# x loaded by halves, biases as rows for TensorE, block bounds on VectorE, every unit scaled by GpSimd, new orders

### What does this kernel compute?

```python
def fp4_quant_dequant(x):
    xb = x.reshape(shape[:-1] + (shape[-1] // 16, 16))
    scale = jnp.maximum(jnp.max(jnp.abs(xb), axis=-1, keepdims=True) / 6.0, 1e-12)
    xn = xb / scale
    idx = jnp.searchsorted(_MID, jnp.abs(xn))
    return (_GRID[idx] * jnp.sign(xn) * scale).reshape(shape)

def fp4_linear(x, w):
    return jnp.einsum('bsk,nk->bsn', fp4_quant_dequant(x), fp4_quant_dequant(w))
...
q = split(ln(x) @ w_q.T + b_q); k = split(ctx @ w_k.T + b_k); v = split(ctx @ w_v.T + b_v)
x = x + softmax(q @ k.T / sqrt(32)) @ v @ w_o.T + b_o
n = ln(x)
h = silu(fp4_linear(n, w_gate)) * fp4_linear(n, w_up)
x = x + fp4_linear(h, w_down)
```

### Which lines change?

- x arrives as two blocks, each contiguous in memory, the second half ahead of the first weight unit; wk comes one weight unit later, wv ahead of wq.
- b_v and b_o are no longer spread over the partitions and added by VectorE and GpSimd. Each is loaded into rows 0, 32 and 64 of one tile, split there into three bf16 parts (ScalarE and VectorE), and added by one product with a tile of ones that opens each accumulation. b_k and b_q come as rows and are turned by TensorE.
- The two activations per unit that made the bounds are one tensor_scalar of VectorE; it and the reciprocal run on 65 (or 33) columns laid out as 5 (3) rows of 13 (11).
- The five weight units and two h units that VectorE scaled are scaled by GpSimd.
- The orders of all engines, of the PSUM banks and of the buffers are new throughout. The down products take chunks 0, 4, 2, 3, 1, 5; the last weight unit (16) is scaled, halved and turned at the end, with h unit 5.

The diff, cut: the other order lists, which hold the same calls in new order, are left out.

```diff
+BIAS_ROWS = 65
...
-    "add_bias": (3, 1, 2, 0),
...
-    "h_times_scale": (0, 4, 2, 5),
-    "h_times_scale_from": (1, 3),
...
-    "w_high": (0, 1, 2, 3, 8, 4, 7, 5, 10, 9, 6, 16, 13, 14, 15, 12, 11),
-    "w_low": (0, 1, 3, 2, 8, 4, 7, 5, 10, 9, 6, 16, 13, 14, 15, 12, 11),
-    "w_times_scale": (1, 0, 3, 4, 7, 10, 9, 6, 16, 13, 15, 12),
-    "w_times_scale_from": (2, 8, 5, 14, 11),
+    "w_high": (1, 0, 2, 3, 5, 4, 8, 10, 7, 9, 6, 13, 15, 12, 14, 11, 16),
+    "w_low": (1, 2, 3, 0, 5, 8, 4, 10, 7, 9, 6, 13, 15, 12, 11, 14, 16),
+    "w_times_scale": (1, 0, 2, 3, 5, 4, 8, 10, 7, 9, 6, 13, 15, 12, 11, 14, 16),
...
-SCALED_BY_DVE = {("w", 2), ("w", 5), ("w", 8), ("w", 11), ("w", 14), ("h", 1), ("h", 3)}
...
+ODD_ROWS = {65: 5, 33: 3}
...
-def block_bounds(nc, act, u, n, floor):
-
-    nth_bound = u.nth("bound", n)
-    act.wait_ge(u.amax_done, u.nth("maxima", n))
-    nc.scalar.activation(u.rec[n], u.amax[n], ACT.Relu, bias=floor[:, 0:1], scale=SIXTH_UP).then_inc(u.div_done, 1)
-    act.wait_ge(u.div_done, 2 * nth_bound - 1)
-    nc.scalar.activation(u.rec[n], u.rec[n], ACT.Identity, bias=floor[:, 1:2], scale=1.0).then_inc(u.div_done, 1)
+def block_inverses(nc, dve, u, n):
+
+    nth_inverse, columns = u.nth("inverse", n), u.amax[n].shape[1] + 1
+    rows = ODD_ROWS[columns]
+    between = u.bounds[:, 0:rows, 0:columns // rows]
+    dve.wait_ge(u.amax_done, u.nth("maxima", n))
+    need(dve, u.rec_done, nth_inverse - 1)
+    nc.vector.tensor_scalar(between, u.amax_odd[n], SIXTH_UP, FLOOR, ALU.mult, ALU.max).then_inc(u.div_done, 1)
+    dve.wait_ge(u.div_done, nth_inverse)
+    nc.vector.reciprocal(u.rec_odd[n].rearrange("p (r c) -> p r c", r=rows), between).then_inc(u.rec_done, 1)
 
 
 def block_factors(nc, act, u, n):
 
     nth_factor = u.nth("factors", n)
-    act.wait_ge(u.amax_done, u.nth("maxima", n))
-    act.wait_ge(u.div_done, 2 * u.nth("bound", n))
+    act.wait_ge(u.rec_done, u.nth("inverse", n))
...
-def block_inverses(nc, dve, u, n):
-    dve.wait_ge(u.div_done, 2 * u.nth("bound", n))
-    nc.vector.reciprocal(u.rec[n], u.rec[n]).then_inc(u.rec_done, 1)
...
-def times_scale_from(nc, dve, u, n, sq):
-    dve.wait_ge(u.rounded, u.nth("rounded", n))
-    nc.vector.tensor_tensor(blocks(u.values[n]), blocks(sq), per_block(u.amax[n]), ALU.mult) \
-        .then_inc(u.scaled_dve, 1)
...
-        bv = dnT[0:CTX, 2 * KC, :]
...
+        b_rows, bk = sb("b_rows", [2 * GROUPS, P]), sb("bk", [P, GROUPS])
+        bias = sb("bias", [BIAS_ROWS, 2 * D])
+        bias_parts, ones = sb("bias_parts", [BIAS_ROWS, 2 * D], BF16), sb("ones", [BIAS_ROWS, P], BF16)
...
-            amax, rec = [sb(f"{kind}_{n}", [P, sum(counts)]) for n in ("amax", "rec")]
+
+            amax, rec = [sb(f"{kind}_{n}", [P, len(values), max(counts) + 1]) for n in ("amax", "rec")]
+            bounds = sb(f"{kind}_bounds", [P, ODD_ROWS[max(counts) + 1], (max(counts) + 1) // ODD_ROWS[max(counts) + 1] + 1])
...
-                sp.dma_start(x_res[:, 2 * n:2 * n + 2, :], by_partition(x)[:, 2 * n:2 * n + 2, :]).then_inc(ld_x[n], 16)
+                sp.dma_start(x_res[:, 2 * n:2 * n + 2, :], x[n].rearrange("p (e d) -> p e d", d=D)).then_inc(ld_x[n], 16)
...
-            def load_bv():
-                sp.dma_start(bv, b_v.partition_broadcast(CTX)).then_inc(ld_bv, 16)
-
-            def load_bo():
-                sp.dma_start(bo[:, :], b_o.partition_broadcast(P)).then_inc(ld_bo, 16)
+            def load_bias():
+
+                sp.wait_ge(bias_zero, 1)
+                sp.dma_start(bias[0:BIAS_ROWS:32, 0:D], b_v.partition_broadcast(3)).then_inc(ld_bv, 16)
+                sp.dma_start(bias[0:BIAS_ROWS:32, D:2 * D], b_o.partition_broadcast(3)).then_inc(ld_bo, 16)
...
+            load_x(1)
             load_u(0)
-            load_x(1)
+            load_bias()
             load_u(1)
+            load_x(0)
+            load_u(2)
+            load_wk()
             load_ctx()
-            load_x(0)
-            load_wk()
-            load_u(2)
             load_u(3)
-            load_bo()
+            load_wv()
             load_wq()
-            load_bv()
+            load_u(8)
             load_u(4)
-            load_u(9)
-            load_wv()
-            load_u(8)
-            load_u(10)
             load_u(5)
...
+            def ones_rows():
+                nc.gpsimd.memset(bias[:, :], 0.0).then_inc(bias_zero, 1)
+                nc.gpsimd.memset(ones[:, :], 0.0).then_inc(ones_ready, 1)
+                for n, row in enumerate(range(0, BIAS_ROWS, 32)):
+                    pool.wait_ge(ones_ready, n + 1)
+                    nc.gpsimd.memset(ones[row:row + 1, :], 1.0).then_inc(ones_ready, 1)
+                pool.wait_ge(ones_ready, 4)
+
+            def amax_zeros():
+                for t in (w_amax, y_amax, h_amax):
+                    nc.gpsimd.memset(t[:, :, :], 0.0).then_inc(amax_zero, 1)
...
-            def add_bias(e):
-                pool.wait_ge(ld_bo, 16)
-                pool.wait_ge(xn_ready, nth("x_layernorm", e))
-                nc.gpsimd.tensor_tensor(x_res[:, e, :], x_res[:, e, :], bo[:, :], ALU.add).then_inc(xb_ready, 1)
...
             w_low(13)
-            w_times_scale(12)
-            w_low(14)
+            w_low(15)
+            w_times_scale(11)
+            w_times_scale(14)
             h_over_scale(0)
-            w_low(15)
             w_low(12)
             h_over_scale(4)
             w_low(11)
             h_times_scale(0)
+            h_over_scale(2)
+            h_low(0)
+            w_low(14)
+            h_times_scale(4)
+            h_times_scale(2)
+            h_low(4)
+            h_over_scale(3)
+            h_low(2)
             h_over_scale(1)
-            h_low(0)
-            h_times_scale(4)
-            h_over_scale(2)
-            h_low(4)
+            h_times_scale(3)
+            h_low(3)
+            h_times_scale(1)
+            h_over_scale(5)
             h_low(1)
-            h_times_scale(2)
-            h_over_scale(5)
-            h_over_scale(3)
             h_times_scale(5)
-            h_low(2)
-            h_low(3)
+            w_times_scale(16)
+            w_low(16)
             h_low(5)
...
+            def turn_biases():
+
+                pe.wait_ge(ld_b, 32)
+                nc.tensor.transpose(sc[:, 1, 0:2 * GROUPS], b_rows[:, :], ident[0:2 * GROUPS, 0:2 * GROUPS]) \
+                    .then_inc(b_turned, 1)
+
             def product_v():
+                pe.wait_ge(bq_ready, 2)
                 pe.wait_ge(ld_ctx, 16)
                 pe.wait_ge(ld_wv, 16)
+                pe.wait_ge(bias_step, 5)
+                pe.wait_ge(ones_ready, 4)
+                nc.tensor.matmul(v_ps, ones[:, 0:CTX], bias_parts[:, 0:D], start=True, stop=False)
                 for c in range(KC):
-                    last = nc.tensor.matmul(v_ps, ctxT[:, c, :], wv[:, c, :], start=(c == 0), stop=(c == KC - 1))
+                    last = nc.tensor.matmul(v_ps, ctxT[:, c, :], wv[:, c, :], start=False, stop=(c == KC - 1))
                 last.then_inc(v_done, 1)
...
+                pe.wait_ge(bias_step, 5)
+                pe.wait_ge(ones_ready, 4)
+                nc.tensor.matmul(bank_of(("o", e))[:, :], ones[:, :], bias_parts[:, D:2 * D], start=True, stop=False)
                 for c in range(KC):
                     last = nc.tensor.matmul(bank_of(("o", e))[:, :], aT[:, e % 2, c, :], wo[:, c, :],
-                                            start=(c == 0), stop=(c == KC - 1))
+                                            start=False, stop=(c == KC - 1))
...
             warm()
             turn_x(2)
-            turn_x(3)
+            turn_biases()
             product_k()
             turn_largest(0)
+            turn_x(3)
             turn_x(0)
+            spread_largest(0)
+            product_v()
+            queries(0)
             turn_x(1)
-            spread_largest(0)
-            queries(0)
+            spread_v()
+            queries(1)
...
-                nc.scalar.activation(bq_scaled[:, :], bq[:, :], ACT.Copy, scale=float(DH) ** -0.5).then_inc(bq_ready, 1)
+                act.wait_ge(b_turned, 1)
+                nc.scalar.activation(bk[:, :], sc[:, 1, 0:GROUPS], ACT.Copy).then_inc(bq_ready, 1)
+                nc.scalar.activation(bq_scaled[:, :], sc[:, 1, GROUPS:2 * GROUPS], ACT.Copy, scale=float(DH) ** -0.5) \
+                    .then_inc(bq_ready, 1)
+
+            def bias_high():
+                act.wait_ge(ld_bv, 16)
+                act.wait_ge(ld_bo, 16)
+                nc.scalar.activation(bias_parts[:, :], bias[:, :], ACT.Copy).then_inc(bias_step, 1)
+
+            def bias_middle():
+                act.wait_ge(bias_step, 2)
+                nc.scalar.activation(bias_parts[0:33, :], bias[0:33, :], ACT.Copy).then_inc(bias_step, 1)
+
+            def bias_low():
+                act.wait_ge(bias_step, 4)
+                nc.scalar.activation(bias_parts[0:1, :], bias[0:1, :], ACT.Copy).then_inc(bias_step, 1)
...
+            bias_high()
             x_layernorm(3)
```

(376 more changed lines are left out.)

495 lines of the change are left out of this document (151 added, 344 removed), and 46 rows, old and new, of tables (FILL_ORDER, HALF_ORDER, SILU_ORDER, SQUARE_ORDER).

### What does the profiler show before the change?

How to read it: one execution, slowest core, us unless ns; L and a number is a source line. 1 busy time by engine, 2 the same in 40 slices (tenths; PEclk the granted TensorE clock), 3 DMA queues, 4 the chain that set the end, 5 groups by cost and what they waited for, 6 DMA issues and landing times.

```text
span 190.4 us, 2811 instructions; the slowest of 8 cores (184.7 to 190.4 us)
## 1 busy us (share of the span) xinstructions
PE 165.9 (87%) x873; PEld 103.0 (54%) x873; DVE 146.2 (77%) x230; ACT 119.7 (63%) x280; POOL 141.6 (74%) x98
## 2 busy tenths in 40 slices
PE   6404999999868999989895899999999989999991
PEld 6403999779747756585352344445444444443440
DVE  0358889999898999998998799948989898470023
ACT  0253654396899999999478675865777857711000
POOL 6054344999979999898896696999999998946000
PEclk9955558999999999999999999999999999999999
DMA  4889999829991469151848896023772499535606
GB/s 118 216 235 327 337 272 275 334 104 133 240 186 34 77 58 203 77 110 38 183 82 222 196 270 117 3 57 67 144 146 51 88 147 194 104 60 97 122 0 222
DMA packets 54582, 28.28 MB, mean 149 GB/s; under 512 B 50779, under 2 KB 50907, under 8 KB 54056
## 3 DMA queue, kind: packets, MB, share of 16 engines
q1 hardware_dynamic: 54280, 28.11, 63.2%
q10 hardware_dynamic: 288, 0.00, 0.1%
HBM read 14.48 MB, written 1.05 MB: 82 GB/s over the span
## 4 chain that ended last, share of the span: by engine, by line
POOL 31%; DMA 20%; issue 12%; DVE 11%; PE 10%; ACT 9%; SPq 4%; DVEq 0%; ACTq 0%; POOLq 0%
POOL half L481 11%; DMA gu<-half 11%; POOL w_raw L266 10%; DMA w_raw<-in_ffn_w 10%; POOL w_raw L289 8%; PE sc L921 5%; ACT probs L1079 2%; DVE w_amax L236 2%; DVE w_raw L277 2%; PE tp L906 2%; PE tp L893 2%; ACT sq L272 2%; ACT pT L1051 2%; DVE w_raw L283 2%; SPq L520 1%
## 5 line engine op out<-in xcount | busy, mean ns | idle before, releaser
L906 PE MATMUL tp<-gu,xT 128*128 128x512 f16 (+1 forms) x288 | 58.2, 361 | 3.4 <-DMA gu<-half 1.9
L481 POOL TENSOR_TENSOR half<-w_raw,half 128x1024 f16<-128x1024 f32 (+1 forms) x23 | 47.0, 2051 | 5.4 <-ACT half L477 5.4
L906 PEld LDWEIGHTS tp<-gu,xT 128*128 128x128 f16 x288 | 27.7, 98 | 33.4 <-DMA gu<-half 2.4
L266 POOL TENSOR_TENSOR w_raw<-w_raw,w_rec 128x1024 f32<-128x1024 f32 (+1 forms) x17 | 32.0, 1882 | 10.6 <-DVE w_rec L261 10.5
L277 DVE SCALAR_TENSOR_TENSOR w_raw<-sq,w_raw 128x1024 f32<-128x1024 f32 (+1 forms) x23 | 26.8, 1167 | 6.9 <-ACT sq L272 6.9
L477 ACT ACTIVATE half<-w_raw 128x1024 f16<-128x1024 f32 (+1 forms) x23 | 24.0, 1047 | 11.4 <-POOL w_raw L289 4.0
L272 ACT ACTIVATE sq<-w_raw 128x1024 f32<-128x1024 f32 (+1 forms) x23 | 23.3, 1015 | 10.1 <-POOL w_raw L266 3.3
L236 DVE TENSOR_REDUCE w_amax<-w_raw 128x64 f32<-128x1024 f32 (+1 forms) x17 | 20.0, 1182 | 8.9 <-DMA w_raw<-in_ffn_w 8.8
L289 POOL TENSOR_TENSOR w_raw<-w_raw,w_amax 128x1024 f32<-128x1024 f32 (+1 forms) x12 | 22.3, 1863 | 3.3 <-ACT w_amax L1159 2.4
L921 PE MATMUL sc<-dnT,gu 128*128 128x512 f16 x99 | 22.7, 379 | 0.9 <-issue 0.6
L283 DVE SCALAR_TENSOR_TENSOR w_raw<-sq,w_raw 128x1024 f32<-128x1024 f32 (+1 forms) x16 | 18.4, 1153 | 0.2
(11 more groups left out here) (109 smaller groups left out, 268.3 us busy)
## 6 DMA issues: line engine op xcount, KB each, us to landing
w_raw<-in_ffn_w SPq DMA_DIRECT2D x16, 512.0 KB, 13.8
x_res<-in_x SPq DMA_DIRECT2D x2, 512.0 KB, 9.7
dnT<-in_wkT SPq DMA_DIRECT2D x1, 1024.0 KB, 13.1
gu<-in_wqT SPq DMA_DIRECT2D x1, 1024.0 KB, 17.4
dnT<-in_wvT SPq DMA_DIRECT2D x1, 1024.0 KB, 22.3
wo<-in_woT SPq DMA_DIRECT2D x1, 1024.0 KB, 6.9
out<-x_res SPq DMA_DIRECT2D x4, 256.0 KB, 2.2
gu<-half SPq DMA_TRANSPOSE x17, 4.4
```

The costliest lines, as they stand in the source:

```text
L266: nc.gpsimd.tensor_tensor(blocks(u.values[n]), blocks(u.values[n]), per_block(u.rec[n]), ALU.mult) \
L481: engine.tensor_tensor(halves_of(kind, n, 1), whole_of(kind, n), halves_of(kind, n, 0), ALU.subtract) \
L906: last = nc.tensor.matmul(bank_of(name)[:, 0:width], yT[:, a, c, t * P:(t + 1) * P], gu[:, units_[0]:units_[-1] + 1, :, w, c * P:(c + 1) * P],
```

### What were the times without the change?

| | before |
|---|---|
| median of 2 runs | 192.65 us (192.26 to 193.03) |
| profiled execution | 192.42 us, span of its slowest core 190.4 us |
| TensorE busy (products) | 165.9 us, 87% |
| VectorE busy | 146.2 us, 77% |
| ScalarE busy | 119.7 us, 63% |
| GpSimd busy | 141.6 us, 74% |
| spans of the 8 cores | 184.7 to 190.4 us |
| granted TensorE clock, mean of a core | 0.942 to 0.964 |

### Did it help?

The edit cost 1.1% of the run time.

The kernel after took 194.82 us (median), the kernel before 192.60 us over all its runs beside it; the ratio is 1.0109, 95% interval 1.0086 to 1.0133. It is slower by about 1%. The forecast was 190.6 us.

A forecast was written before the change was run, and what follows sets the result against it. TensorE was taken to set the end from 120 us on. Start +2 us, bias products +1 us and GpSimd's late work +2 us, against about 7 us of TensorE's waits, gave -2 us: 190.6 us, range 186.0 to 196.0.

The forecast's parts named there:

- TensorE sets the end from 120 us on: In 120 to 140 us TensorE is busy without a gap, and so is GpSimd; ScalarE and VectorE don't end last.
- The key product starts later for one more load ahead of its weights, +2 us: At the start, one more 512 KB unit loaded ahead of wk delays the key product by 1.7 us, summed as +2 us.
- Bias products, +1 us: On TensorE, five added bias products cost under 2 us, entered in the sum as +1 us.
- About 7 us of TensorE's waits between 40 and 120 us that relief of ScalarE and VectorE might take: Less work on ScalarE and VectorE and a shorter chain per unit may remove about 7 us of TensorE's waits.
- GpSimd's late work, +2 us: Four of GpSimd's seven added scalings fall behind 110 us, where it has no idle time; entered as +2 us.
- as a rival all 8 us of it: GpSimd regains none of its 8 us, every h unit is late, end about 197 us; slower by over 2%: 0.18.

### Why was the prediction wrong?

The forecast was 190.6 us, 2 us faster; the kernel took 194.82 us, ratio 1.0109 (1.0086 to 1.0133) to the kernel before.

**The main cause is the new place of one product group.** In the first row tile the gate and up products now take chunk 4, which needs weight unit 9, as the third group instead of the fourth. Unit 9 is turned late: on the slowest core its DMA transpose is issued at 92.3 us behind two 512 KB loads and lands 8.3 us later. TensorE is there after 24 products instead of 36, stands idle for 1.4 to 3.4 us, and on six of eight cores runs at a lower clock afterwards (0.54 of full speed in the 7 us from 100 us on the slowest). The stretch from the first to the 96th gate and up product went from 22.2 to 24.0 us in the mean of the cores, of a span that grew by 1.8 us. Of these 1.8 us, 0.6 are idle time (2.8 us of waits in the stretch, 2.3 before), and the other 1.2 are products that ran at the lower clock. With chunk 4 put third in the kernel before, and nothing else changed, that kernel took 200.38 us beside 195.04 us, 2.6% more. With chunks 0 and 1 put ahead of chunk 4 in the kernel after, it took 192.82 us beside 195.03 us, and its ratio to before went from 1.0026 to 0.9894 on that chip.

**The step that failed:** the sum of the prediction has no term for the new orders; it put them at nothing without a reason, and never read one against the time at which each unit is turned. With that one place mended the kernel is 1.1% faster than before, about what was forecast. But the terms that were to give this didn't come in, as the list shows, so the agreement would be luck.

The other steps, in turn. Times are means of the eight cores in the traces of before and after where nothing else is said.

- **TensorE sets the end from 120 us on:** borne out. From 120 to 180 us it is busy for 58.8 us on the slowest core after and 58.5 us before. The chain of waits passes mostly through GpSimd there, but 7 us less of GpSimd's work, in four scalings cut short, made the stretch behind the 96th gate and up product only 0.6 us shorter, on another chip.
- **The key product starts later for one more load ahead of its weights, +2 us:** missed. It starts at 16.8 us, 16.5 us before. It now waits for the context, which is loaded behind these weights. The DMA engines of the slowest core moved 320 GB/s from 10 to 20 us, 290 before; that what was spread over 128 and 77 partitions is gone from the queue fits this, but no run here isolates it.
- **Bias products, +1 us:** too small as a term for TensorE's added work. Between the start of the key product and the first gate product TensorE is busy for 73.1 us instead of 71.1. The bias products are 2.1 us of the slowest core's work. The value product, moved ahead into the stretch of low clock (0.66 from 28 to 33 us), takes 5.7 us there instead of 3.6.
- **About 7 us of TensorE's waits between 40 and 120 us that relief of ScalarE and VectorE might take:** the mis-sized term of the sum. TensorE stood idle for 6.4 us in that window, so the term took all of it as gained; 5.8 us are left, the new wait for unit 9 among them. From the key product to the first gate product, ahead of that wait, the idle time went from 4.6 to 2.8 us. These 1.8 us gained and the 2.0 us of new work cancel: the first gate product starts at 92.8 us, 92.2 us before. VectorE wasn't relieved at all: 8.6 us of scalings left it, but the bounds put 5.5 us on it and the splitting of the biases 3.3 us, and its sum went from 146.2 to 148.0 us on the slowest cores. ScalarE's 12.6 us less of work bought nothing that the end shows.
- **GpSimd's late work, +2 us, and as a rival all 8 us of it:** missed. GpSimd's sum grew by 11.6 us on the slowest cores, 8.1 of them as forecast and 3.3 for clearing new tiles at the start, yet the stretch behind the 96th gate and up product takes 73.6 us, 74.1 us before. With four of the moved scalings cut to a 64th of their width, 7 us of GpSimd's work, that stretch was 73.0 us. With the three early ones cut, some 5 us of its work, the first gate product started at 93.1 us, as in the unchanged kernel on the same chip, and the wait for unit 9 stayed.

What stays open: what the lower clock alone costs the kernel's time. With the wait filled by spare products the clock no longer fell to half but to 0.81, and the kernel took 196.1 us, where the kernel before took 193.3 and 194.9; but the spare products outlasted the wait by up to 2.1 us, and no unchanged kernel ran beside it. And the size of the loss differs by chip: 1.1% in the first comparison, 0.3% (from 0.2% faster to 0.7% slower) on another chip, where TensorE shows a clock of 0.81 on four cores in dense stretches.

### What carries over to other kernels?

When an order of work is new, write down for each product group when its latest operand lands and when the engine will ask for it; one group that is asked for 3 us too early can outweigh all the work that a change takes off other engines. Count the idle time of the engine that sets the end before crediting relief elsewhere: it can gain no more than that. A transfer moved ahead in a shared queue moves others back: with the transpose ahead of its two loads, the wait passed from TensorE's operand to VectorE's, and the stretch took 24.1 us as it had taken 24.0.

### What did the runs show of the hardware?

- An idle time of TensorE was followed by a clock near 0.5 on some cores and not on others. In the kernel after, waits of 2.77 us (core 1) and 1.37 us (core 4) left it at 1.00, and waits of 2.83 to 3.40 us on the other six brought it down. With four late scalings cut short, a wait of 3.36 us (core 3) left it at 1.00, and one of 2.32 us (core 6) brought it down.
- A clock of 0.81 came between dense 16-bit products on both chips of the experiments, mostly for 3 to 15 us at a time, and nowhere from 80 us on in the traces of before and after. In the kernel with the filled wait cores 0 to 3 had it for 14 us and cores 4 to 7 for 5 us. It can take two cores of a die and leave the others: with chunks 0 and 1 ahead of chunk 4, cores 2 and 3 had it from 98 to 113 us and cores 0 and 1 from 133 to 148 us.
- The same 72 products took 15.70 us at full clock, 17.1 to 18.5 us with a stretch of half clock (the kernel after), and 16.0 to 18.1 us with stretches of 0.81 (the filled wait).
- The DMA transpose of unit 9 took 5.2 to 5.7 us from issue to landing behind one 512 KB load, and 6.4 to 8.4 us behind two.
